# Order of the softmax sums and of the older unit's values in a gated attention

**Profiler page.** One profiled execution on the slowest core, in us unless ns is written; L12 is line 12 of the kernel. 1 busy time (PEld: TensorE's weight loads), 2 busy tenths in 40 slices (PEclk: granted clock), 3 DMA queues, 4 the chain that ended last, 5 costly groups with the idle time before them and its releaser, 6 DMA issues. The chain is left out here.

```text
span 910.2 us, 16736 instructions
## 1 busy us (share of the span) xinstructions
PE 823.5 (90%) x6132; PEld 662.6 (73%) x6132; DVE 702.3 (77%) x1061; ACT 532.2 (58%) x1516; POOL 336.4 (37%) x477
## 2 busy tenths in 40 slices
PE   1588999999999999976999999998999997999997
PEld 1477888888888888863778888886655554888886
DVE  7897999999999998797564555557898895665643
ACT  5767877877788777723543333334677774333332
POOL 1234444444444444414333332212285543122410
PEclk9979999999999999989999999999999998999999
DMA  4101010101010100007223333221000001112001
GB/s 166 47 2 70 2 70 2 71 1 71 1 71 2 71 1 25 2 1 271 52 99 117 104 121 111 79 70 46 27 1 2 2 1 69 35 36 69 0 1 47
DMA packets 13707, 46.30 MB, mean 51 GB/s; under 512 B 1952, under 2 KB 5376, under 8 KB 11328
## 3 DMA queue, kind: packets, MB, share of 16 engines
q1 hardware_dynamic: 13488, 45.27, 14.6%
q10 hardware_dynamic: 144, 0.03, 0.0%
HBM read 44.12 MB, written 1.18 MB: 50 GB/s over the span
## 5 line engine op out<-in xcount | busy, mean ns | idle before, releaser
L423 ACT ACTIVATE square<-ps 128x128 bf16<-128x128 f32 x384 | 101.7, 302 | 7.6 <-PE ps L242 6.2
L1361 POOL TENSOR_TENSOR moe_w_lo<-moe_w_all,moe_w_hi 128x384 fp32r<-128x384 f32 x48 | 56.2, 1203 | 121.8 <-ACT moe_w_hi L1471 121.8
L242 PE MATMUL ps<-wt_hi,xq 128*128 128x512 f32 (+1 forms) x256 | 88.0, 362 | 10.7 <-DVE wt_lo L654 10.7
L579 POOL TENSOR_TENSOR rstd<-rstd,half_neg 128x6 f32<-128x6 f32 x64 | 93.4, 1459 | 5.0
L584 POOL TENSOR_TENSOR probs<-probs,total 128x512 f32<-128x512 f32 x32 | 44.7, 1398 | 127.2 <-DVE total L700 127.2
L423 ACT ACTIVATION_READ_ACCUMULATOR square<-ps 128x1 f32 x384 | 87.6, 233 | 0.0
L1980 ACT ACTIVATE ca_probs<-ps 128x512 f32<-128x512 f32 x128 | 69.5, 595 | 28.1 <-PE ps L1894 26.9
L1487 ACT CAST moe_in_hi<-moe_inner 128x512 fp32r<-128x512 f32 x48 | 29.8, 621 | 93.5 <-DVE moe_inner L1568 93.5
L242 PE MATMUL ps<-wt_lo,xq 128*128 128x512 f32 (+1 forms) x256 | 83.4, 347 | 0.0
L1400 PE MATMUL ps<-moe_hT_hi,moe_w_hi 128*128 128x512 f32 x192 | 75.8, 395 | 5.0 <-POOL moe_w_lo L1361 4.4
L2065 DVE TENSOR_REDUCE context_mx<-ps 128x4 f32<-128x1024 f32 x64 | 75.9, 1211 | 2.2 <-PE ps L1863 2.1
(11 more groups left out here) (240 smaller groups left out, 2405.9 us busy)
## 6 DMA issues: line engine op xcount, KB each, us to landing
moe_w_all<-in_experts SPq DMA_DIRECT2D x8, 1152.0 KB, 5.9
w_in<-in_wt SPq DMA_DIRECT2D x8, 1024.0 KB, 5.7
moe_shares<-route_rows SPq DMA_DIRECT2D x14, 384.0 KB, 3.7
wp_in<-in_wp SPq DMA_DIRECT2D x8, 512.0 KB, 3.5
moe_shares<-route_rows SPq DMA_DIRECT2D x14, 256.0 KB, 3.9
ffn_codes<-in_codes SPq DMA_DIRECT2D x8, 384.0 KB, 3.2
ffn_w_scales<-in_code_scales SPq DMA_DIRECT2D x8, 384.0 KB, 3.8
moe_shares<-route_rows SPq DMA_DIRECT2D x14, 128.0 KB, 3.6
```

Source lines behind the costliest of these rows:

```text
L242: last = mm(ps[:, first + bank, col:col + width], left[:, c, tokens], w[:, c, wcol:wcol + width], start=(j == 0), stop=(j == len(steps) - 1))
L423: last = nc.scalar.activation(square[:, i % 2, j, :], ps[:, bank, (j % 4) * P:(j % 4) * P + P], ACT.Square, scale=float(HD) ** -0.5, accum ...
L579: nc.gpsimd.tensor_tensor(rstd[:, i % 2, :], rstd[:, i % 2, :], k.half_neg[:, 0:6], ALU.pow).then_inc(s["rstd_ready"], 1)
L1361: last = nc.gpsimd.tensor_tensor(w_lo[:, b, cols], w_all[:, b, cols], w_hi[:, b, cols].bitcast(F32), ALU.subtract)
```

**Timings so far.**

- time, median of 3 runs: 910.57 us (910.3 to 912.99)
- time of the profiled execution: 912.29 us
- its span in the profile: 910.2 us
- mean granted TensorE clock: 0.98
- busy in the span: TensorE, weight loads: 823.5 us (90%), 662.6 us (73%)
- VectorE, ScalarE, GpSimd: 702.3 us (77%), 532.2 us (58%), 336.4 us (37%)

**Task.**

```python
ln_out = _ln(hidden_states, ln_w, ln_b)
q = _ln(_fp8_linear_pertensor(ln_out, wq, wq_scale, q_in_scale).reshape(b, s, g, hpg, d), qln_w, qln_b)
k = _ln(_fp8_linear_pertensor(ln_out, wk, wk_scale, k_in_scale).reshape(b, s, g, d), kln_w, kln_b)
v = _fp8_linear_pertensor(ln_out, wv, wv_scale, v_in_scale).reshape(b, s, g, d)
core = _gqa(q, k, v).reshape(b, s, nh * d)          # softmax(q k^T / sqrt(d)) v, 16 heads, 8 groups, d = 128
...                                                 # qx from ln_out; kx, vx from cond
xout = _gqa(qx, kx, vx).reshape(b, s, nh * d)
cat = jnp.concatenate([core, xout], axis=-1)
catq = _div_clamp_fp8(cat, proj_smooth)             # divide, clamp, round to bf16, round to fp8
return jnp.einsum('bsi,oi->bso', catq, wproj) * (proj_in_scale * proj_w_scale)
```

**Modification.** Three pieces of the step are put in another order; no instruction is added or removed.

- VectorE: the first softmax sums of unit h-1 come behind the rounding of unit h-2's second half instead of ahead of it. The second sums come right behind the two additions of unit h-2's outputs, ahead of the third queries and of the weight sums.
- TensorE: the second values of unit h-2 come ahead of the first transposes of unit h.
- ScalarE: the scaling of those values comes ahead of the first keys of unit h and of the first exponential of unit h-1.

```diff
@@ TensorE, step(h)
                 if is_unit(h - 1):
                     scores(h - 1, 0)
+                if is_unit(h - 2):
+                    values(h - 2, 1)
                 if here:
                     turn_tile(h, 0)
-                if is_unit(h - 2):
-                    values(h - 2, 1)
                 if is_unit(h - 1):
                     scores(h - 1, 1)
@@ ScalarE, step(h)
                 if here:
                     copy_values(h, 1)
+                if is_unit(h - 2):
+                    take(h - 2, 1)
+                if here:
                     keys(h, 0)
                 if is_unit(h - 1):
                     exponent(h - 1, 0)
-                if is_unit(h - 2):
-                    take(h - 2, 1)
@@ VectorE, step(h)
                     queries(h, 0)
-                if is_unit(h - 1):
-                    totals(h - 1, 0)
                 if h == 0:
                     quantise_rows(2)
                 if is_unit(h - 2):
                     quantise(h - 2, 1)
+                if is_unit(h - 1):
+                    totals(h - 1, 0)
                 if ahead and h % 2 == 0:
                     sum_weights(g + 1, 0)
...
                     add_outputs(h - 2, 0)
                     add_outputs(h - 2, 1)
+                if is_unit(h - 1) and h < LAST:
+                    totals(h - 1, 1)
                 if here:
                     queries(h, 2)
                 if ahead and h % 2 == 0:
                     sum_weights(g + 1, 1)
-                if is_unit(h - 1) and h < LAST:
-                    totals(h - 1, 1)
                 if ahead and h % 2 == 0:
                     centre_weights(g + 1, 1)
```

**Outcome.** The kernel needs nearly the same time, 0.34% more.

The changed kernel takes 914.72 us, median of six runs, against 910.75 us for the kernel before in the same comparison: a ratio of 1.0034, 95% interval 1.0023 to 1.0045. It is slower by a third of a per cent, where 901 us was forecast.

What follows compares the result with a forecast made beforehand. VectorE, busy 49.08 of 50 us, was taken as the engine without room, with TensorE also setting a floor. Stretching saved, part given back and new waits: -20 + 8 + 2 = -10 us, about 901 us, range 894 to 910.

Steps and rivals of the forecast that it cites:

- the stretched rounding: VectorE's L97 and L98, slowed beside GpSimd's multiply of the probabilities: 20 us of stretching, most of it expected to go.
- the second site's 10 us: VectorE's stretching of the rounding at the second softmax sums: 10 us expected to be saved, less some 2 us.
- the new waits: Waits expected to arise at the second softmax sums' site: some 2 us, taken off its 10 us saving.
- the other 10 us of stretching: VectorE's stretching at the first site: 10 us, about 8 given back as third and fourth normalisations come hardly earlier.
- the strongest way to a slower kernel: GpSimd's delayed multiply holds reciprocal roots back 2 us a step, 28 us against 20 saved: about 918 us; slower 0.11.
- the hole: TensorE's idle time, 9.7 us in all waiting for normalised rows; the second values, moved ahead of first transposes, fill it.

**Why the prediction was wrong.**

**The main cause.** The kernel got slower because the second softmax sums went ahead of the third queries. Those queries read the PSUM bank that the first projection of the next step writes. With 0.88 us of sum and reciprocal ahead of them, that projection starts 2.93 us behind the additions instead of 2.51 in the steps read, and TensorE waited for the queries 13 times, 4.5 us in all. VectorE then came to the next step's rows before their reciprocal root was there: its wait for the first root of a step rose from 1.2 to 12.5 us over all steps.

The measure is the stretch from the first to the last rounding of the attention's values in the profile: 319.6 us before, 323.5 with the change. The move of the second sums, made alone in the kernel before, lengthens it to 323.9 us; taken out of the change, the stretch is 319.4 us and the kernel takes 911.92 us, a ratio to before of 1.0003 (0.9993 to 1.0012). Putting only the queries back ahead of the sums takes the changed kernel from 914.72 to 908.8 us and the stretch to 316.6 us. So the second sums gain 2.8 us by going ahead of the weight sums (319.4 to 316.6) and lose 6.9 by going ahead of the queries (316.6 to 323.5).

**What was right: the stretched rounding.** The prediction read 20 us of VectorE time as lost in two rounding instructions, the clamp (L97) and the masking (L98), that ran beside GpSimd's multiply. 18.4 us of it went. The sum had no term for the weight residuals, which now ran beside the multiply in their place and took 7.1 us more. The Trainium skill says in "SBUF — State Buffer", section "Who interferes with whom", that VectorE and GpSimd share one pair of SBUF ports, that a VectorE instruction in a two-port mode and a GpSimd instruction keep each other off it, the first to start having it for its whole length, and that a VectorE instruction with two SBUF inputs competes with a GpSimd one that reads SBUF. The trace agrees that the two engines hold each other up: the masking took 0.43 us alone and 1.15 us beside the multiply, and the residuals, which have two SBUF inputs, took for example 1.61 us instead of 1.17. Whether the masking ran in such a mode the trace does not show.

**The step that failed: the second sums.** The prediction said of them "the second site's 10 us should be kept, less some 2 us of new waits". Made alone, that move did take 9.3 us off the clamp, but the new waits were 11.1 us instead of 2 and a weight residual took 2.6 us more: the stretch grew by 4.3 us instead of shrinking by 8. The prediction took VectorE's 98% busy share as the bound and looked at what the multiply would run beside, but not at who waits for the instruction that the sums were put in front of. As the projection is later, its squares are later, and so is the first reciprocal root of the step; the rounding meanwhile is earlier. So VectorE comes to the normalisation before the root is there: its wait for roots rose from 3.0 to 14.1 us with this move alone and to 20.2 us with the whole change. Read step by step, the wait for the first of a step's four roots was 1.2 us in all before, 8.5 with this move alone, 12.5 with the whole change, and 1.2 again with only the queries put back.

**A second term of the same wait.** The earlier rounding also meets the root. Timeline of the kernel after (L101 rounds to fp32r, L580 is the power of the root, L673 the normalisation):

```profile
211.94 1.23 DVE L101 TENSOR_TENSOR catq<-scaled,power 128x1024 fp32r<-128x1024 bf16 x1
212.04 2.31 POOL L580 TENSOR_TENSOR rstd<-rstd,half_neg 128x6 f32<-128x6 f32 x1
...
214.38 0.96 DVE L673 TENSOR_TENSOR qn<-ps,rstd 128x768 f32<-128x768 f32 x1 [1.21 <-POOL rstd L580]
```

The root takes 1.32 us undisturbed. Here it began 0.10 us behind the last rounding instruction and took 2.31 us, and VectorE then stood idle for 1.21 us. In the kernel before, the root of this step started at 211.68, ahead of the rounding instruction at 212.65, and took 1.38 us. From 98 to 347 us the first root of a step took 2.2 to 2.3 us in nine of twelve steps of the changed kernel, and 1.38 to 1.78 us in every step with only the queries put back.

**The first sums were judged rightly.** Moving them would save the other 10 us of stretching, and the prediction gave back 8 of these, because the multiply would stand ahead of two roots in GpSimd's queue. With the first sums put back, the stretch is 324.8 us instead of 323.5: the move is worth 1.3 us, where 2 were forecast. That wait was also named as the strongest way to a slower kernel, at 28 us. It is real but small: the wait for the third and fourth roots rose from 1.8 to 7.8 us, and it stayed at 7.8 us in the kernel with the queries put back, which is no slower than the one before. With the multiply put between the two roots the stretch is 320.6 us, but there the wait for roots fell by 1.5 us only and a weight residual by 2.5.

**The values filled the hole, for nothing.** With the moves of TensorE and ScalarE alone the stretch is 321.0 us, 1.4 more than before: the third projection came sooner, and VectorE, full, came no sooner to what depends on it. Together with the first sums the two moves come out even (319.4 us).

**Occupancy.** The Trainium skill, "Perfetto Trace Analysis", section "Identifying the Most-Contended Engine", says to take the engine with the highest occupancy as the bottleneck and to work on it first. Here that was VectorE with 49.08 of 50 us, and it was half of the truth: with 1.81 us less busy in 50 us the kernel was slower, because the freed time went into waits. That the loop over projection, squares, root and normalisation was about as long as VectorE's work is a reading that fits the runs and is not measured by itself. The second sums alone took work off VectorE and put it in the loop's way (323.9 us against 319.6), moving TensorE's and ScalarE's work alone gained nothing (321.0), and all moves together, with the third queries left ahead of the sums, gave 316.6. No run took work off VectorE and changed nothing else.

Not settled: how the 4.3 us divide between the late projection, the roots that meet the rounding, and the stretched residual. They come together in each run that has the move, and no run separated them. An estimate from the step shown: 0.42 us earlier, its root would have begun 0.32 us ahead of the rounding instruction instead of 0.10 behind it, so the late projection seems to bring about the meeting.

**What to carry to other kernels.**

Before an instruction is moved in front of another on a full engine, look at who waits for the other, above all at a read that frees a PSUM bank: 0.88 us of work ahead of one cost more than 9 us taken off the same engine gained. A busy share near 100% says that an engine has no room, not that taking work off it shortens the step: here the freed time turned into waiting. Where instructions of two engines stretch one another, find out what the moved one will stretch next.

**What the runs showed of the hardware that was not expected.**

The granted clock can fall in a stage that no edit touched. Stage by stage, the kernel after and then the kernel with the multiply between the roots, around the handover from the experts to the channel attention (columns as in the earlier trace rows):

```profile
620.00:630.00 10.00, 10.00 (x49) 8.35 (x49) 7.41 (x17) 3.31 (x6) 0.20 (x1) 1.00 0.01 2
630.00:640.00 10.00, 6.53 (x42) 4.51 (x41) 8.48 (x15) 6.12 (x12) 6.02 (x21) 1.00 0.44 152
640.00:650.00 10.00, 9.50 (x87) 6.68 (x85) 6.71 (x7) 5.22 (x11) 2.03 (x2) 1.00 0.02 9
650.00:660.00 10.00, 9.51 (x116) 5.82 (x114) 9.40 (x15) 7.67 (x15) 1.96 (x10) 1.00 0.01 2
```

```profile
620.00:630.00 10.00, 10.00 (x50) 8.36 (x49) 7.21 (x17) 3.31 (x6) 0.07 (x1) 1.00 0.01 2
630.00:640.00 10.00, 6.54 (x35) 4.61 (x33) 8.46 (x14) 5.36 (x11) 5.96 (x22) 0.89 0.39 141
640.00:650.00 10.00, 10.00 (x50) 7.49 (x49) 5.33 (x5) 3.38 (x6) 2.18 (x2) 0.50 0.05 18
650.00:660.00 10.00, 10.00 (x60) 6.42 (x60) 3.61 (x4) 4.10 (x8) 0.00 (x0) 0.50 0.01 2
```

In both TensorE was busy for 10.0 us and then 6.5 of 10 us, in instructions of the same code. In one the clock stayed at 1.00 (2.4 GHz), in the other it fell to 0.50 (1.2 GHz) and came back only after 670 us (0.73 from 670 to 680 us); the span behind the attention's last rounding instruction was 522.1 us (405.1 to 927.2) against 505.5 us (406.2 to 911.7). What decides between the two is not shown by these runs. It seems to go with the edits, though. The traces of three reordered kernels show the fall: the moves of TensorE and ScalarE alone, the first sums back, and the multiply between the roots. All 14 executions of these took 916 us or more, and seven of the ten with the second sums alone 921 us or more, while none of the 39 executions of the kernel before took over 913.3 us. So a change of order in the attention may cost a stage some 240 us later its clock, which in the device time is more than the order gains or loses in the attention itself; how is not shown.

The root, a GpSimd instruction on six numbers per partition, was stretched by 0.99 us by a VectorE instruction that had started 0.10 us before it, while the VectorE instruction kept its 1.23 us. The other way round the VectorE instruction lost nothing: in the kernel before, the scaling (L99) began at 233.31, inside a root that ran from 232.97 to 234.46, and took 0.43 us, as in the mean of all.
